# A macaron block (mixture of experts, attention, mixture of experts): another order in the head, and attention's normalizations and rotation partly on Pool

## What was changed

In the head TensorE issues unread matmuls (`ones_busy`), router(0) comes before the second transposes, VectorE spreads its weight splits and makes the second table in the first slots of the blocks. In attention Pool forms the sum of the rotation that its subtraction reads, VectorE writes the high part straight from cosine and sine parts, Pool subtracts the means of both normalizations, and VectorE's other work is set elsewhere between its maxima. TensorE gets unread matmuls ahead of `qk` and `qk_swapped`. In the second phase the last placing and scatters are moved.

```diff
 # Pool
+            def att_apply(b):
+                gp.wait_ge(att_norm[2], 2 * b + 2)
+                gp.wait_ge(a_xt_filled, b)
+                for t in range(BT):
+                    op = gp.tensor_scalar(xn[:, t, :], x_tok[:, b * BT + t, :], mv[:, t, 0:1], rstd[:, t:t + 1],
+                                          ALU.subtract, ALU.mult)
+                op.then_inc(a_ln_done, 1)
+            def pre_apply(u):
+                first, many = unit_tiles(u)
+                gp.wait_ge(rstd_ready, 2 * u + 2)
+                for c in range(first, first + many):
+                    op = gp.tensor_scalar(rows1[:, c, 0:D], x_tok[:, c, :], fmv[:, c, 0:1], frstd[:, c:c + 1],
+                                          ALU.subtract, ALU.mult)
+                op.then_inc(ln_done, 1)
             def low_rotated(b, p):
+                gp.wait_ge(sin_done, b + 1)
+                if b:
+                    gp.wait_ge(rot_ready, b)
+                gp.tensor_tensor(rot, t_cos, t_sin, ALU.add).then_inc(rot_sum, 1)
+                gp.wait_ge(rot_sum, b + 1)
                 gp.wait_ge(rot_hi_done, b + 1)
...
             def beside_second(i):
-                if 5 <= i < 7:
-                    scatter(2 * PAIRS - 1, i - 5)
+                if i == 5:
+                    scatter(2 * PAIRS - 1, 0, 1)
...
             def batch(b, p, norm, more):
+                if b >= 1 and norm:
+                    post_rstd_of(b + 3)
+                    att_rstd(b + 3)
+                    att_apply(b + 3)
...
                 if more:
                     low_rotated(b + 2, p)
+                if b >= 1:
+                    pre_apply(FIRST_UNIT + b - 1)
...
             pre_rstd(2)
+            scatter(0, 0, 1)
             pre_rstd(3)
-            scatter(0, 0, 1)
...
-            gp.tensor_scalar(bet, bet, 0.5, None, ALU.mult).then_inc(halved, 1)     # now beside slots 8 and 10
-            gp.tensor_scalar(gam, gam, 0.5, None, ALU.mult).then_inc(halved, 1)
-            gp.memset(arena[:, 0:2048], 1.0).then_inc(ones_set, 1)
 # TensorE
+            def ones_busy(bank, many):
+                for _ in range(many):
+                    pe.matmul(ps[:, bank, :].rearrange("p (c n) -> p c n", c=CH), ones_r[:, :],
+                              ones_r[:, :].unsqueeze(1).broadcast_to([P, CH, P]), start=True, stop=True)
             def head():
+                pe.wait_ge(consts_set, 4)
+                ones_busy(Y_BANK, 12)
                 transpose_x(0)
+                router(0)
                 transpose_x(1)
-                router(0)
...
                 rank(2)
+                ones_busy(Y_BANK, 14)
                 pe.wait_ge(rank_steps, 5)
                 totals(1)
                 rank(3)
+                ones_busy(Y_BANK, 4)
...
             # blocks
                     if s == 0 and phase == 0:
                         turn_rows(n0)
+                        ones_busy(Y_BANK, 2)
...
-                    if phase == 0 and 1 <= s < 3:
-                        keep_busy(Y_BANK, 4 * s)
+                    if phase == 0 and s < 3:
+                        keep_busy(Y_BANK, 4)
...
             # batch, ahead of qk(b + 2, p)
+                elif b == 1:
+                    scores_owned(b + 1, 5)
+                    keep_busy(2 * (5 % MAX_BUF), 4)
...
                 step(b, p, 5, place_next)
                 if project_next:
+                    if b:
+                        scores_owned(b + 1, 6)
+                        keep_busy(2 * (6 % MAX_BUF), 2)
                     qk_swapped(b + 2, p)
...
                 if s == 7:
+                    rank(u)
                     totals(3)
-                    rank(u)
 # VectorE
             def head():
...
+                pre_apply(2)
+                pre_apply(3)
                 rank_blocks(0)
                 list_blocks(0)
-                pre_apply(2)
-                pre_apply(3)
-                for e in range(3):
-                    split_low(e)
+                split_low(0)
                 logits_of(2)
                 gating(2)
+                split_low(1)
+                add_chosen(2)
+                split_low(2)
...
-                placing(3)
-                rank_blocks(1)
-                list_blocks(1)
...
             def rotate_sin(b, p, bank=M1):
...
-                vec.tensor_tensor(rot, t_cos, t_sin, ALU.add).then_inc(rot_sum, 1)
-                vec.wait_ge(rot_sum, b + 1)
-                vec.tensor_copy(rot_hi[:, p, :, :], rot).then_inc(rot_hi_done, 1)
+                vec.tensor_tensor(rot_hi[:, p, :, :], t_cos, t_sin, ALU.add).then_inc(rot_hi_done, 1)
...
             def batch(b, p, tail=True, place_next=True, project_next=True, norm=True):
+                u = FIRST_UNIT + b - 2
+                late = 1 <= b < BATCH - 2
                 # late: the sum of combine(b + 3) after maxima 0, its apply after divide(b - 1, 1),
                 # the statistics of a_norm(b + 3) before maxima 4, gating(u) after maxima 7
...
-                if norm:
-                    a_norm(b + 3, stats_part=False)
-                if tail:
-                    pre_apply(FIRST_UNIT + b - 1)
             def beside_first(s):
+                if s == 0:
+                    rank_blocks(1)
+                if s == 1:
+                    list_blocks(1, last_part=False)
+                if s == 2:
+                    list_blocks(1, first_part=False)
...
                 if s == 7:
+                    placing(u)
                     rank_blocks(3)
-                    placing(u)
```

More of the change, by code:

```diff
@@ L506, in beside_first @@
                     gate_exp(0)
+                if i == 8:
+                    gp.tensor_scalar(bet, bet, 0.5, None, ALU.mult).then_inc(halved, 1)
+                    gp.tensor_scalar(gam, gam, 0.5, None, ALU.mult).then_inc(halved, 1)
+                if i == 10:
+                    gp.memset(arena[:, 0:2048], 1.0).then_inc(ones_set, 1)
+                    gp.wait_ge(halved, 2)
                 if 12 <= i < 12 + GROUPS:
@@ L547, in batch @@
                     second_ids(PAIRS + b - 2)
+                if b >= 1 and norm:
+                    post_rstd_of(b + 3)
+                    att_rstd(b + 3)
+                    att_apply(b + 3)
                 if b == BATCH - 1:
                     scatter(PAIRS + b - 3, 0, 1)
-                elif b >= 3:
-                    scatter(PAIRS + b - 3, 0)
                 if b >= 1:
@@ L555, in batch @@
                     low_rotated(b + 2, p)
-                if norm:
+                if 3 <= b < BATCH - 1:
+                    scatter(PAIRS + b - 3, 0)
+                if b >= 1:
+                    pre_apply(FIRST_UNIT + b - 1)
+                if b == 0:
                     post_rstd_of(b + 3)
                     att_rstd(b + 3)
+                    att_apply(b + 3)
                 if 3 <= b < BATCH - 1:
@@ L596, in _ @@
             scatter(7, 0, 1)
-            gp.tensor_scalar(bet, bet, 0.5, None, ALU.mult).then_inc(halved, 1)
-            gp.tensor_scalar(gam, gam, 0.5, None, ALU.mult).then_inc(halved, 1)
-            gp.memset(arena[:, 0:2048], 1.0).then_inc(ones_set, 1)
-            gp.wait_ge(halved, 2)
             blocks(0)
@@ L1157, in head @@
                 copy_x(2)
+                copy_x(3)
                 split_high(6)
-                copy_x(3)
                 split_high(7)
@@ L1163, in head @@
                 second_rows(5)
-                second_rows(6)
             def rows_high(n):
@@ L1202, in blocks @@
                     pick(n0)
-                    second_rows(7)
                 for s in range(SLOTS + 1):
@@ L1304, in beside_first @@
             def beside_first(s):
+                if s == 0:
+                    second_rows(6)
+                if s == 2:
+                    second_rows(7)
                 if s == 9:
@@ L1434, in gating @@
                 vec.wait_ge(gate_steps, at.now())
-                vec.tensor_tensor(gap[:, first:first + many], top[:, 0:many, 1], top[:, 0:many, 0], ALU.subtract)\
-                    .then_inc(gap_ready, 1)
                 for t in range(many):
@@ L1449, in gating @@
                                   picks[:, u % 2, 1, 0:many, :], ALU.add).then_inc(members_set, 1)
+                vec.tensor_tensor(gap[:, first:first + many], top[:, 0:many, 1], top[:, 0:many, 0], ALU.subtract)\
+                    .then_inc(gap_ready, 1)
             def add_chosen(u):
@@ L1620, in head @@
                 add_chosen(0)
-                pre_stats(3)
                 logits_of(1)
                 placing(0)
+                pre_stats(3)
                 gating(1)
@@ L1628, in head @@
                 vec.wait_ge(b_steps, 3)
+                pre_apply(2)
+                pre_apply(3)
                 rank_blocks(0)
                 list_blocks(0)
-                pre_apply(2)
-                pre_apply(3)
-                for e in range(3):
-                    split_low(e)
+                split_low(0)
                 logits_of(2)
```

(46 more changed lines are left out.)

## The program it belongs to

```python
# x: 8 x 256 x 128, float32
x = x + 0.5 * ffn(layernorm(x))
x = x + attention(layernorm(x))          # 16 heads of 8, rotary, softmax, w_o
x = x + 0.5 * ffn(layernorm(x))          # the same weights

def ffn(x):                               # 8 experts, 128 -> 512 -> 128, two a token
    logits = einsum('btd,de->bte', x, Wg) + bg
    top2_vals, top2_idx = top_k(logits, 2)
    scores = softmax(top2_vals)
    y = W2[e] @ gelu(x @ W1[e] + b1[e]) + b2[e]      # for the two chosen experts
    return layer_norm(x + sum(scores * y)) * gamma + beta
```

## Where the time went without the edit

| | us |
|---|---|
| median of 3 runs | 489.96 (488.42 to 490.22) |
| profiled execution, its own time | 486.56 |
| its span | 484.8 |
| PE busy in it | 398.5 (82%) |
| DVE busy | 354.6 (73%) |
| ACT busy | 256.2 (53%) |
| POOL busy | 214.0 (44%) |

### Profiler output for the unedited kernel

The page is one execution under the profiler, slowest core; times in us unless marked ns, Lnnn a source line. Parts: engine busy times, 40 slices in busy tenths (PEclk is TensorE's granted clock), DMA queues, the critical chain, the costliest instruction groups (busy, mean ns, idle before and its releaser), DMA issues. The chain is left out here.

```text
span 484.8 us, 10335 instructions
## 1 busy us (share of the span) xinstructions
PE 398.5 (82%) x3212; PEld 325.9 (67%) x3212; DVE 354.6 (73%) x1148; ACT 256.2 (53%) x517; POOL 214.0 (44%) x268
## 2 busy tenths in 40 slices
PE   1543499999999997989888989899899899999810
PEld 1532388998799875666666666676588788998700
DVE  5798435656786778999999999886467745568856
ACT  2520246765556544757665756675665555665400
POOL 5387774583545221211114243424047757345531
PEclk9999999999999997999999999999899999999965
DMA  9711821113111027970000000001111121132231
GB/s 270 265 38 49 241 61 56 50 51 100 45 43 34 24 61 239 317 231 24 1 23 13 13 12 13 24 12 34 44 34 56 52 66 56 54 93 78 78 108 44
DMA packets 32691, 37.71 MB, mean 78 GB/s; under 512 B 4992, under 2 KB 27520, under 8 KB 32240
## 3 DMA queue, kind: packets, MB, share of 16 engines
q1 hardware_dynamic: 27632, 27.32, 19.1%
q0 software_dynamic: 4544, 9.35, 5.8%
q10 hardware_dynamic: 464, 0.38, 0.4%
HBM read 26.64 MB, written 20.36 MB: 97 GB/s over the span
## 5 line engine op out<-in xcount | busy, mean ns | idle before, releaser
L1188 ACT ACTIVATE stage<-ps 128x512 f32<-128x512 f32 x78 | 46.6, 598 | 79.9 <-PE ps L723 79.7
L1773 DVE TENSOR_REDUCE mx<-ps 128x4 f32<-128x1024 f32 x64 | 77.2, 1213 | 5.9 <-PE ps L836 5.8
L1244 ACT ACTIVATE stage<-ps 128x1024 f32<-128x1024 f32 x64 | 65.5, 1023 | 26.4 <-PE ps L847 25.7
L1659 DVE TENSOR_TENSOR ring_hi<-ps,ring_hi 128x512 fp32r<-128x512 f32 x78 | 53.9, 691 | 34.0 <-ACT ring_hi L1195 33.5
L746 PE MATMUL ps<-w_hl,ring_hi 128*128 x234 | 65.0, 346 | 0.8 <-DVE stage L1667 0.8
L500 POOL DMA_INDIRECT expert_y<-stage x39 | 38.9, 998 | 52.2 <-DVE stage L1667 51.3
L747 PE MATMUL ps<-w_hl,ring_hi 128*128 x312 | 60.9, 236 | 0.0
L481 POOL DMA_INDIRECT sorted_x<-rows,place_at x32 | 35.5, 1108 | 56.1 <-DVE place_at L1480 49.9
L1653 DVE TENSOR_TENSOR bx<-ps,bx 128x128 fp32r<-128x128 f32 x78 | 22.5, 288 | 50.7 <-ACT bx L1170 50.2
L500 POOL DMA_INDIRECT expert_y<-stage,arena x39 | 38.9, 997 | 39.4 <-DVE stage L1667 35.7
L747 PEld LDWEIGHTS ps<-w_hl,ring_hi 128*128 128x128 f32 x312 | 53.9, 191 | 0.0
(11 more groups left out here) (199 smaller groups left out, 1046.9 us busy)
## 6 DMA issues: line engine op xcount, KB each, us to landing
sorted_x<-fill SPq DMA_DIRECT2D x8, 1096.5 KB, 16.9
stage<-w SPq DMA_DIRECT2D x16, 256.0 KB, 6.7
y_got<-expert_y SPq DMA_DIRECT2D x24, 128.0 KB, 2.6
stage<-sorted_x SPq DMA_DIRECT2D x39, 64.5 KB, 1.8
arena<-sorted_x SPq DMA_DIRECT2D x39, 64.5 KB, 1.9
x_tok<-x SPq DMA_DIRECT2D x4, 256.0 KB, 5.2
sorted_x<-rows,place_at POOLq DMA_INDIRECT x64, 2.4
stage<-sel SPq DMA_DIRECT2D x1, 1024.0 KB, 6.2
```

What stands on the lines that cost most here:

```text
L1188: act.activation(g_full[:, s, :], ps[:, H_BANK, :], ACT.Gelu).then_inc(g_done, 1)
L1244: act.activation(prob[:, 2 * v:2 * v + 2, :], ps[:, at:at + 2, :], ACT.Exp, scale=SCALE)\
L1659: vec.tensor_tensor(bg_lo[:, s, :, :].rearrange("p c n -> p (c n)"), ps[:, G_BANK, :], bg_hi[:, s, :, :].rearrange("p c n -> p (c n)").bit ...
L1773: vec.tensor_reduce(mx[:, t, :].rearrange("p (r g j) -> p r j g", r=2, g=2)[:, pair, 2 * jp:2 * jp + 2, :], ps[:, at:at + 2, :].rearrange( ...
```

## Expected

The prediction took VectorE and Pool's scatters to bound the head, and VectorE to be busy 23.14 of 24 us in attention. 489.96 - 6 (head) - 6 (attention) - 2 (second hand-over) = 476 us, range 468 to 485.

## Measured

Faster: a run takes 1.8% less time than it did.

| | before | after |
|---|---|---|
| median, us | 488.58 (10 runs, 487.62 to 493.20) | 480.88 (9 runs, 478.14 to 482.73) |
| ratio, 95% interval | | 0.9824 (0.979 to 0.9857) |
| profiled execution, its own time, us | 486.56 | 481.71 |
| its span, us | 484.8 | 479.9 |
| busy PE / DVE / POOL, us | 398.5 / 354.6 / 214.0 | 412.8 / 340.4 / 244.6 |

The kernel is faster by 7.7 us in the medians, 8.6 us by the ratio (488.6 x 0.0176); 14 was forecast. The two profiled executions lie only 4.9 us apart, so what the traces show is good for where time goes, to two or three microseconds, and the timed runs decide on sums.

A forecast was written before the change was run, and what follows sets the result against it.

The forecast's parts named there:

- The head, -6 us, by 8 us of earlier start and 2 back: Head: first block starts at about 46 instead of 54.02 us; 2 of the 8 us were expected back, so -6 us.
- the listing: Head: VectorE's listing of the blocks, begun at 48.20 us, moves into the first slots; TensorE starts on about 48.2 instead.
- it ends earlier and should not hold the blocks: Head: Pool's queue, with a scatter of 4.51 us where others take 0.96, ends earlier once VectorE's splits are spread.
- Attention, -6 us, 1.2 us in each of five batches: Attention: VectorE loses 2.6 us of some 22.6 a batch; 1.2 us a batch shows over five batches, -6 us.
- Pool's operations may hold some of VectorE's: Attention: Pool's new operations may hold some of VectorE's, a reason why 1.2 of 2.6 us a batch shows.
- The hand-over, -2 us: Second hand-over: last ranks placed before the totals are worked on, no row store between the last two scatters; -2 us.
- The way to the other side: Late rotated rows cost TensorE 2 us in six batches, unread matmuls hold back ranks: 492 us; given little, slower 0.05.

The follow-up runs named there:

- listing put back: The kernel after, but VectorE makes the second table at the end of the head again, ahead of the first block's low part; 483.68 us, ratio 0.9881 against before.
- all combinations late: The kernel after, but in all batches the combination's sum, statistics and apply stand between the later maxima, as before the change; 484.38 us, ratio 0.9885 against before.
- batch 1's combination late: The kernel after, but in batch 1 the fifth batch's combination (sum, statistics, apply) stays between the later maxima; 480.60 us, ratio 0.9829 against before.

## Review

### Why the time fell by 8 us, where 14 were forecast

The main cause of the faster time is the head: TensorE starts the first block 5 to 8 us earlier, and some 5 us of it last. With the change's head alone the kernel took 483.7 us against 488.1 (ratio 0.9895, 0.9851 to 0.994), with its attention alone 490.8 against 488.1 (1.0032, 0.9997 to 1.0067). The second hand-over gives 1.9 us in the traces of before and after, and more beside the new head: from block 12 to 13 of the second phase it takes 2.5 us in all five kernels with the change's hand-over, 4.4 in the two with the old one and the old head, 6.6 with the new head and the old hand-over. Sum by these: -5.1, +1.6, and -4.1 for the hand-over beside the new head, -7.6 us, for a measured -7.7. That it meets so closely is luck: the first two terms are uncertain by about 2 us each, and the last is of single traces.

**The head, -6 us, by 8 us of earlier start and 2 back.** The size was about right, and the reason for what comes back was wrong. The prediction gave 6 us of the start to the listing, 2 to quicker router matmuls, and expected the listing beside the first blocks to cost 2. The listing is worth 4.7 to 5.0 us of block 0's start, by the traces of kernels that differ in its place and have the same speed of the second router. The routers came out in two ways: with the same head the second one took 1.03 us in three traces and 1.84 or 1.85 in three, with the third placing of the tokens at 42 or at 44 us, for 42.8 before. The rest of the start was not taken apart.

What comes back is lost at Pool's queue, of which the prediction said that it ends earlier and should not hold the blocks. The scatters ended at 65.95 us, as before at 65.82, bound by VectorE's third placing, which was no earlier, and no longer by a scatter of 4.51 us. That long scatter was of one execution: in the kernel with attention alone, whose head is the old one, the longest was 1.50 us and the scatters ended at 63.8; with the new head they ended between 63.0 and 65.95 in six traces. So the lead of 8.5 us at block 7 met the first store of results, whose landing frees the buffer of block 8's rows, and 3.6 us went. What moved that store forward was taking 2.9 us of halvings and a fill from in front of it. With them put back the kernel is 3.2 us slower by the middles (0.9889, 0.9845 to 0.9933), and in its trace the store is 2.4 us later and the stretch from block 7 to block 8 2.3 us longer. With the listing put back it is 2.8 us slower by the middles, with intervals that overlap: of its 5 us at the start block 8 gives a part back, for it then waits less for the store.

**Attention, -6 us, 1.2 us in each of five batches.** This step failed: batches 2 to 5 fell by 0.4 to 0.7 us each and batch 1 grew by 3.2, so that with 0.9 won in batch 0 attention gave nothing. VectorE was relieved as counted: 23.14 to 21.01 us of 24. But a batch has two parts, up to the end of VectorE's cosine product (of the rotation) and from it on. Batch 4 before, then after (TensorE, its weight loads, VectorE, ScalarE and Pool busy, granted clock):

```profile
266.97:280.77 13.80, 12.46 (x127) 8.95 (x126) 13.38 (x39) 9.30 (x14) 4.81 (x7) 1.00 0.05 16
280.77:290.18 9.41, 8.06 (x91) 5.90 (x95) 9.00 (x30) 5.02 (x8) 3.30 (x6) 1.00 0.03 9
```

```profile
264.80:278.90 14.10, 12.83 (x129) 9.29 (x127) 13.66 (x47) 9.43 (x14) 6.29 (x11) 1.00 0.03 11
278.90:287.50 8.60, 8.05 (x91) 5.91 (x95) 6.19 (x18) 4.68 (x7) 6.97 (x8) 1.00 0.05 17
```

All of the relief fell behind the product, 9.0 to 6.2 us of VectorE. There the path is one of TensorE and ScalarE (projection, placing, the copy of the shifted queries, weighing, values, placing), 8.62 us in the kernel after in each of batches 1 to 5, so only 0.8 us of the 2.8 shortened the batch. Up to the product it is VectorE's path, busy 13.7 of 14.1 us, and the work in it did not shrink: the two pairs of mean subtractions (1.0 us) and one of the maxima (1.1) went out, and the combination's sum, its statistics and the first step of its applying (2.3) and the end of the gating (0.5) came in. The chain of waits of the kernel after shows the change of hands, here in batch 4 (start, us, who):

```profile
278.15 0.15 DVE fmv L1450
278.30 0.58 DVE arena L1803
278.89 0.04 issue
278.93 0.39 PE ps L651
...
280.81 0.61 ACT ring_lo L1282
281.42 0.04 issue
281.46 1.93 PE ps L956 x32
...
287.35 0.11 PE ps L887 x2
```

So batches 2 to 4 came to 21.9, 22.5 and 22.7 us, and the kernel with the new head alone has the same three within 0.2 us, by nothing but the gap subtraction set behind other work; 1.4 us of its gain lie in attention for this. Batch 1 pays 3.2 us, a term that the prediction does not have: it is the first with the early combination and still carries the late one of batch 0 into its first part. With its combination put back late batch 1 took 21.2 us, and batch 2 took 26.7 instead, for the double load had only moved. Beside this, Pool's sum now guards the cosine buffer, which costs 1.5 us at block 33.

**Pool's operations may hold some of VectorE's.** True, and larger than thought where the order allows it: with all combinations late, two of them took 1.40 us each for 0.34, and batches 3 and 4 were longer than before, 23.8 and 24.1 us. The change's own order, in which maxima stand beside Pool's sum and subtraction, avoids these 2.1 us a batch; they are a loss against the kernel before that it does not have, and no gain.

**The hand-over, -2 us.** 1.9 us in the traces of before and after; right, as far as single traces go. That the earlier head makes the old hand-over 2.2 us longer was not foreseen, and cost the kernel with the head alone these 2.2 us; why it does is not shown.

**The way to the other side** named late rotated rows in six batches and ranks held back by unread matmuls. Neither was seen: the part behind the product is 8.62 us in all of batches 1 to 5, and behind the fourteen unread matmuls of the head TensorE waited 1.64 us for VectorE, so they held back no rank.

### What to carry to other kernels

Before counting what an engine is relieved of, cut the loop where its longest path changes hands: only the part in which this engine ends the waits can shrink by it, and work moved into that part from the other eats the gain. When work goes to Pool, look for what VectorE has beside it; here operations that read PSUM alone were good company, two-operand ones from SBUF were not. And when a stretch starts earlier, follow each buffer's release to the queue that gives it: here a 2.9 us chore ahead of one store was worth about as much, 3 us by the middles of the runs, as 5 us of listing on VectorE. And before two traces are compared by time of day, set several traces of the same code beside each other: here they differed by 2.7 us after 42 us.

### What the hardware showed that was not expected

- VectorE and Pool held each other up by whole instructions. A cast of 4 elements took 0.79 us and a subtraction of two 1.19 us beside a Pool subtraction of 1.28 us, where each takes 0.17 to 0.20; combinations of 128x128 took 1.40 us for 0.34; Pool's sum took 1.78 us for 1.28 when VectorE's came first. The Trainium skill, page "SBUF — State Buffer", section "Who interferes with whom", states such a lock for the whole of an instruction, won by the one that starts first, and exempts VectorE's instructions with at most one SBUF input outside its two-port modes; the maxima, at 1.21 to 1.22 us in the traces of before, of after and of all combinations late, agree.
- One of Pool's scatters took 4.51 us for 0.96 in the kernel before, beside six subtractions of 128x512 on VectorE that ended at 34.2 us. But beside the same six, in the kernel with attention alone, three scatters took 0.96, 1.02 and 1.50 us. With two subtractions at a time the longest was 1.46 us in six traces. What holds a scatter in one execution and not in another stays open.
- Pool subtracts a mean from 128x128 in 0.80 us; VectorE took 0.34 to 0.40 at the same, and 0.30 apart in a row.
- TensorE's wait at block 8 and the granted clock after it went together. It waited 1.88 us in the kernel after, 2.76 with the halvings back and 0.17 with the listing in the head; the granted clock of 72 to 78 us was 0.72, 0.50 and 1.00, and the stretch from block 7 to 8 took 5.4, 7.7 and 2.9 us.
- Twelve unread matmuls from 5.46 us on had TensorE's transposes start at 10.75 us at full clock (0.62 us for four, 1.09 before), but from 12 to 18 us the granted clock was 0.68, from 18 to 24 us 0.50, and the second router ran as slowly as before the change (1.85 us for eight). With the same head and the same twelve matmuls three other traces had it in 1.03 us, at a granted clock of 0.77 to 0.85 from 12 to 18 us, and their third placing came 1.9 to 2.7 us earlier. The second router in the kernel after, then with batch 1's combination late:

```profile
14.51 1.85 PE L684 MATMUL ps<-const,x_t 128*128 128x8 f32 x8 [0.84 <-ACT x_t L1179]
```

```profile
13.21 1.03 PE L684 MATMUL ps<-const,x_t 128*128 128x8 f32 x8 [0.84 <-ACT x_t L1179]
```
